# A mixture-of-experts layer around attention: when token rows are scattered, and which engine fills two attention buffers

## The chip, the cores and the metric

The kernel runs on one core of one Trainium2 chip. The metric is device time in microseconds for one execution. The core has five engines that run their own instruction streams: TensorE (PE, with its weight loads shown as PEld), VectorE (DVE), ScalarE (ACT), GpSimd (POOL) and SyncE (SP), which here only starts DMAs. They meet through semaphores. Sixteen DMA engines move the data.

## The reference

The input is 16 sequences of 256 tokens of 128 numbers (4096 tokens). Three blocks follow one another, each on a layer norm of what came before:

```python
x = x + 0.5 * _L0_ffn_ref(_layernorm(x), gate_w, w1, w2, w3)
x = x + _L0_attn_ref(_layernorm(x), WQ, WK, WV, WO)
x = x + 0.5 * _L0_ffn_ref(_layernorm(x), gate_w, w1, w2, w3)
```

The feed-forward block has 8 experts; each token goes to the two with the largest gate logits, and takes `w2(silu(w1 x) * (w3 x))` of both, weighted by a softmax over these two. The attention is causal, with 16 heads of 8 numbers.

## The kernel before

**Tiles and sets.** The 4096 tokens are 32 token tiles of 128, in 8 groups of 4. For the first feed-forward block they are cut into three sets of `RT[0..2]` token tiles that begin at `R0[0..2]`. For each set the kernel works out, from the gate logits of the set's tokens, a row for each of the two choices of each token (`places`, `rows_of_tokens`), so that tokens of one expert lie together. `scatter(s, t, ks)` on POOL writes the split rows `xs` of a token tile to these rows of `sorted_x[s]` in HBM, one indirect DMA for each of the two choices. `sorted_x[s]` has been filled with zeros before by `fill(s)` on SP's queue.

**Units.** The experts then work through `sorted_x[s]` in expert tiles of 256 rows, which the text calls units. Set s has `NT[s]` of them, and `U_TILE[s]` is its first. The first block has units 0 to 52 (`U_SECOND` is 53). For a unit, SP loads it with a transposing DMA (`load`, ring of `D_XT` = 6 buffers), PE multiplies it (`tile_up`), ACT takes the silu (`hidden`), DVE the product, ACT and DVE split it in two halves (`hidden_high`, counted by `hi_done`, and `low_part`), PE multiplies again (`tile_down`, counted by `y_ready`), ACT copies out (`y_copy`, ring of 4 buffers `yb`) and SP stores (`store`). PE's order is down of unit n, then up of unit n+3 (`LAG` = 3). `gather` on POOL brings the results back to the tokens, and `add` on DVE adds them to X.

**Queues.** SP issues in program order on one queue (q1 in the profile). In the loop over `k` in SP's `experts`, step k issues the loads that are due, then `store` of unit k - 3. A load of unit k + 6 waits for the up product of unit k (`h3_ready`). The first load of set s waits until all its scatters have landed (`scattered[s]`), and `second_set` places the loads of a later set from step `Y_TILE[s] - 2` on, three units a step.

**Start.** DVE takes the layer norm's sums (`statistics`: BN_STATS, BN_AGGR, 4 tiles each) group by group; POOL works out `r_rstd` and `r_shift` (`route_norm`); ACT normalises and splits; DVE writes the low half (`rows_low`); PE transposes and multiplies by the gate. In between, DVE runs the selection of a set's experts, a chain of small instructions (`highest`, `second`, `places`, `rows_of_tokens`, the last of which writes `row`). POOL begins to scatter after its last `route_norm`.

**Toward attention.** Near the end of the third set, `first_groups` on PE, ACT and DVE begins the attention of the first two groups: DVE `attention_norm` and `normalise`, POOL `layer_norm`, PE `x_transpose` and projections. The keys and queries lie in `zc`, which also serves as landing buffer of the expert weights (`wstage`) at the start, and must hold zeros and ones outside the key rows (`key_columns` on POOL). The values lie in `vaug`, which must be zero but for a column of ones (`value_columns` on POOL). `masks` makes the causal masks on POOL. SP writes the keys to `zc` in `stack`.

Of the kernel before, what the change touches and what calls it, by code (L numbers as in the profile page):

```python
# [29 lines left out]
F32 = mybir.dt.float32  # L30
# [29 lines left out]
R0 = (0, 8, 19, 0, 16)  # L60
RT = (8, 11, 13, 16, 10)
# [37 lines left out]
def build_macaron(nc, x_in, w_up1, w_up3, w_down, w_small, out, batches):  # L99
# [8 lines left out]
    with ctx:  # L108
# [26 lines left out]
        zeros = sb("zeros", [P, 2 * D], F16)  # L135
        bounds = sb("bounds", [P, E, ETILES], F32)
# [11 lines left out]
        r_stats = sb("r_stats", [P, 4, TILES, 6], F32)  # L148
        r_meanvar = sb("r_meanvar", [P, 4, TILES, 2], F32)
        r_var_eps = sb("r_var_eps", [P, 4, TILES], F32)  # L150
        r_rstd = sb("r_rstd", [P, 4, TILES], F32)
        r_shift = sb("r_shift", [P, 4, TILES], F32)
# [157 lines left out]
        vaug_set = sem("vaug_set")  # L310
        out_done = sem("out_done")
# [15 lines left out]
        CONSTS = 23  # L327
# [47 lines left out]
        GATHERS = ([(0, t, k) for t in range(RT[0]) for k in range(2)],  # L375
# [46 lines left out]
        def _(sp):  # L422
# [19 lines left out]
            fill(2)  # L442
# [69 lines left out]
            def first_groups(k):  # L512
                if k == U_SECOND - LAG - 1:
                    keep_products(0, 0)
                if k == U_SECOND - LAG:
                    sp.wait_ge(consts, CONSTS)
                    for half in range(2):
# [42 lines left out]
        def _(pool):  # L560
# [27 lines left out]

            def masks():
                ps.memset(causal[:, :, :], 0.0).then_inc(consts, 1)  # L590
                ps.memset(causal_t[:, :, :], 0.0).then_inc(consts, 1)
                pool.wait_ge(consts, 21)
# [4 lines left out]

            ONES = struct.unpack("<f", struct.pack("<HH", 0x3C00, 0x3C00))[0]

            def key_columns():  # L600


                pool.wait_ge(w_lo, 13)
                for par in range(2):
                    for side, value in ((0, 0.0), (1, ONES)):
                        ps.memset(zc[:, par, side].rearrange("p a b -> p (a b)").bitcast(F32), value)\
                            .then_inc(consts, 1)

            def value_columns():

                ps.memset(vaug[:, :], 0.0).then_inc(vaug_set, 1)
                pool.wait_ge(vaug_set, 1)
                ps.memset(vaug[:, :, :, :, DK:DK + 1], 1.0).then_inc(vaug_set, 1)
# [30 lines left out]

            def scatter(s, t, pace=None, ks=range(2)):
# [88 lines left out]
        def _(act):  # L734
# [17 lines left out]
            def normalise_first(g):  # L752
# [4 lines left out]
                for t in range(TILES):  # L757
                    s_.activation(r_xn[:, g % 2, t, :], X[:, (TILES * g + t) * D:(TILES * g + t + 1) * D], ACT.Identity,
                                  bias=r_shift[:, g % 4, t:t + 1], scale=r_rstd[:, g % 4, t:t + 1])\
# [181 lines left out]
            def first_groups(slot):  # L941
# [7 lines left out]
                if slot == first + 3:  # L949
                    act.wait_ge(vaug_set, 2)  # L950
# [40 lines left out]
        def _(dve):  # L991
# [220 lines left out]
            dve.wait_ge(x_loaded[0], 16)  # L1212
            statistics(0, 0, 0)
            dve.wait_ge(x_loaded[1], 16)
            statistics(0, 1, 1)
            for g in range(GROUPS):
                if g + 2 < GROUPS:
                    dve.wait_ge(x_loaded[g + 2], 16)
                    statistics(0, g + 2, (g + 2) % 4)
# [11 lines left out]
                rows_low(0, g)  # L1231
                if g == 3:
# [147 lines left out]
            def paced_adds(p, unit):  # L1380
                for d, (s, t, k) in enumerate(GATHERS[p]):
                    if k == 1 and unit == gather_unit(p, d) + LAG:
# [85 lines left out]
        def _(pe):  # L1468
# [400 lines left out]
            for k in range(AHEAD):  # L1869
                score_products(1, 1, k, None, score_banks(k), 1)  # L1870
                score_masks(score_banks(k))
                if k == 1:
                    pe.wait_ge(vaug_set, 2)
# [54 lines left out]
```

## Time and profile before

| | |
|---|---|
| median of three runs | 609.02 us (607.7 to 610.31) |
| the profiled execution's own time | 608.14 us |
| its span, first to last instruction | 606.4 us |
| PE, DVE, ACT, POOL busy | 83%, 76%, 62%, 49% of the span |
| mean granted TensorE clock | 0.975 of full speed |
| bytes moved by DMA | 71.18 MB, 117 GB/s over the span |

The profiled execution took 1.7 us more than its span, for what lies around the first and last instruction. It is 0.9 us under the median. The shares are means over stages with different limits, so the argument has to be made stage by stage: start (0 to 58 us), first feed-forward block (58 to 184), attention (184 to about 455), second feed-forward block.

### The profile page before, as it was taken

The numbers are of one execution on the slowest core, as the hardware profiler recorded it, in microseconds if no ns is written. First come the engines' busy times: TensorE is split into PE (matmuls) and PEld (weight loads), VectorE is DVE, ScalarE is ACT, GpSimd is POOL, SyncE is SP. The second block draws the span as 40 slices with busy tenths as digits, with TensorE's granted clock in tenths as the row PEclk, the third lists the DMA queues.
The fourth block names the chain that finished last, engine by engine and source line by source line (L and its number), as shares of the span: only waits on it lengthen the run. The fifth ranks groups of instructions, "written<-read, shape, count | busy, mean of one in ns | idle before, by whom it ended". The sixth has DMA issues, their size and how long they took to land.

```text
span 606.4 us, 17848 instructions
## 1 busy us (share of the span) xinstructions
PE 503.5 (83%) x6291; PEld 383.2 (63%) x6291; DVE 461.7 (76%) x1096; ACT 373.2 (62%) x691; POOL 295.7 (49%) x341
## 2 busy tenths in 40 slices
PE   1432999999687888989899998898888799999994
PEld 1321989888572445556555555565547689989983
DVE  4895666667878568988888889877537776688997
ACT  5881776666471355566666565565666567768884
POOL 7467777557642313333232331245460670377773
PEclk9999999999797789999999999999999999999998
DMA  9982777779534203735212121031014464574232
GB/s 278 323 260 78 166 166 178 173 144 166 103 98 129 63 19 107 207 114 166 89 38 76 46 71 37 7 122 34 32 42 93 120 166 117 142 184 119 72 88 62
DMA packets 126980, 71.18 MB, mean 117 GB/s; under 512 B 58288, under 2 KB 120496, under 8 KB 126896
## 3 DMA queue, kind: packets, MB, share of 16 engines
q1 hardware_dynamic: 119472, 54.82, 33.9%
q0 software_dynamic: 7424, 15.22, 10.2%
q8 instruction: 55, 0.90, 0.6%
q14 instruction: 29, 0.24, 0.1%
HBM read 19.40 MB, written 38.27 MB: 95 GB/s over the span
## 4 chain that ended last, share of the span: by engine, by line
PE 34%; DVE 23%; issue 4%; ACT 2%; DVEq 0%; ACTq 0%
DVE negmax L1275 10%; PE bank L1723 4%; PE bank L1713 4%; PE bank L1483 4%; PE bank L1485 4%; PE bank L1484 4%; DVE X L1174 3%; DVE pt L1157 3%; PE bank L1735 3%; PE bank L1764 2%; PE bank L1741 2%; PE bank L1614 2%; PE bank L1616 2%; PE bank L1622 2%; ACT pt L912 1%
## 5 line engine op out<-in xcount | busy, mean ns | idle before, releaser
L668 POOL DMA_INDIRECT yg<-sorted_y,row x116 | 118.8, 1024 | 138.6 <-PE bank L1741 80.2
L912 ACT ACTIVATE pt<-bank 128x768 f32<-128x768 f32 x128 | 103.8, 811 | 106.0 <-PE bank L1741 105.9
L1275 DVE TENSOR_REDUCE negmax<-bank 128x6 f32<-128x768 f32 x128 | 121.7, 954 | 38.2 <-PE bank L1723 37.2
L654 POOL DMA_INDIRECT sorted_x<-xs,row x116 | 119.3, 1028 | 52.3 <-issue 27.6
L1165 DVE SCALAR_TENSOR_TENSOR pt<-bank,pt 128x512 f32<-128x512 f32 x117 | 80.8, 690 | 63.4 <-PE bank L1485 42.0
L802 ACT ACTIVATE pt<-bank 128x512 f32<-128x512 f32 x117 | 69.8, 596 | 29.6 <-PE bank L1485 26.7
L1157 DVE TENSOR_TENSOR pt<-pt 128x512 f16<-128x512 f32 x117 | 79.7, 681 | 0.3 <-ACT pt L808 0.3
L808 ACT ACTIVATE pt<-pt 128x512 f16<-128x512 f32 x117 | 73.2, 626 | 1.0 <-DVE pt L1165 1.0
L1614 PE MATMUL bank<-w2h,pt 128*128 (+1 forms) x468 | 68.3, 219 | 3.0 <-ACT pt L808 2.8
L1713 PE MATMUL bank<-zc 63*128 63x128 f16 (+1 forms) x512 | 44.8, 255 | 28.3 <-DVE negmax L1275 23.9
L1616 PE MATMUL bank<-w2l,pt 128*128 (+1 forms) x468 | 67.2, 219 | 0.0
L815 ACT ACTIVATE yb<-bank 128x256 f32<-128x256 f32 x93 | 35.6, 383 | 42.3 <-DMA sorted_y<-yb 28.2
L1723 PE MATMUL bank<-causal,ident_b 128*128 128x256 bf16 x256 | 52.3, 288 | 0.0
L1713 PEld LDWEIGHTS bank<-zc 63*128 63x128 f16 x512 | 15.0, 95 | 58.4 <-DVE negmax L1275 46.2
L1614 PEld LDWEIGHTS bank<-w2h,pt 128*128 128x128 f16 x468 | 45.8, 98 | 8.3 <-issue 5.9
L1741 PE MATMUL bank<-causal_t,ident_b 128*128 128x256 bf16 x256 | 49.8, 277 | 0.0
L1483 PE MATMUL bank<-pt,w1h 128*128 128x256 f16 x154 | 42.7, 277 | 7.4 <-DMA pt<-sorted_x 7.3
L1622 PE MATMUL bank<-w2h,pt 128*128 (+1 forms) x468 | 45.7, 220 | 3.2 <-DVE pt L1157 3.0
L1616 PEld LDWEIGHTS bank<-w2l,pt 128*128 128x128 f16 x468 | 45.6, 98 | 2.6
L1735 PE MATMUL bank<-zc 64*128 64x256 f16 (+1 forms) x512 | 43.2, 246 | 3.6 <-ACT pt L912 3.6
L1764 PE MATMUL bank<-pt,vaug 128*32 128x256 f32 x512 | 42.6, 398 | 0.2 <-ACT ot L891 0.2
L1484 PE MATMUL bank<-pt,w1h 128*128 128x256 f16 x154 | 42.6, 276 | 0.0
(177 smaller groups left out, 1210.7 us busy)
## 6 DMA issues: line engine op xcount, KB each, us to landing
sorted_y<-yb SPq DMA_DIRECT2D x93, 128.0 KB
zc<-qk_rows SPq DMA_DIRECT2D x96, 64.0 KB
qk_rows<-qksplit SPq DMA_DIRECT2D x8, 512.0 KB, 2.7
sorted_x<-zeros SPq DMA_DIRECT2D x1, 2944.0 KB, 12.7
sorted_x<-zeros SPq DMA_DIRECT2D x1, 2560.0 KB, 21.1
sorted_x<-zeros SPq DMA_DIRECT2D x1, 2304.0 KB, 13.7
sorted_x<-zeros SPq DMA_DIRECT2D x1, 2176.0 KB, 10.1
X<-x_in SPq DMA_DIRECT2D x8, 256.0 KB, 5.0
```

The costliest lines, as they stand in the source:

```text
L654: ps.indirect_dma_start(out=sorted_x[s], out_offset=bass.IndirectOffsetOnAxis(ap=row[:, s, k, t:t + 1], axis=0), in_=xs[:, R0[s] + t, :], ...
L668: ps.indirect_dma_start(out=yg[:, a % D_YG, k, :], out_offset=None, in_=sorted_y[s], in_offset=bass.IndirectOffsetOnAxis(ap=row[:, s, k, t ...
L802: s_.activation(silu[:, n % D_H], bank[:, B_H1 + n % 2, :], ACT.Silu, scale=1.0 / WSCALE)\
L808: s_.activation(hidh[:, n % D_HID], prod[:, n % D_H], ACT.Copy).then_inc(hi_done, 1)
L912: s_.activation(pt[:, hg, (u % 2) * 768:(u % 2 + 1) * 768].rearrange("p (a n) -> p a n", a=2), bank[:, B_ST:B_ST + 2, 0:384], ACT.Exp, sca ...
L1157: v_.tensor_tensor(hidl[:, q], prod[:, n % D_H], hidh[:, q], ALU.subtract)\
L1165: v_.scalar_tensor_tensor(prod[:, n % D_H], bank[:, B_H3 + n % 2, :], 1.0 / WSCALE, silu[:, n % D_H], ALU.mult, ALU.mult).then_inc(prod_do ...
L1275: v_.tensor_reduce(negmax[:, q % 2, k], bank[:, b0:b0 + 2, 0:384].rearrange("p a (s k) -> p a s k", k=P), AX.X, ALU.max, negate=True).then ...
L1614: t_.matmul(dst[u], hidh[:, q, toks[u][c]], w2h[:, cols], start=u + c == 0, stop=False, skip_group_check=True)
L1616: t_.matmul(dst[u], hidh[:, q, toks[u][c]], w2l[:, cols], start=False, stop=False, skip_group_check=True)
L1713: t_.matmul(bank[:, b0 + a, qb * P:(qb + 1) * P + qb * P], zc[rows, par, 0, u, q0:q0 + P], zc[rows, par, 1, u, e * SEQ:q0 + P], start=qb = ...
L1723: last = t_.matmul(causal_ends(bank[:, b0 + a, :]), ident_b[:, :], causal[:, 0:2, :], start=False, stop=True, skip_group_check=True)
```

## The change

1. **Sets.** The first three sets have 8, 10 and 14 token tiles in place of 8, 11 and 13. With them the units of the sets are 15, 17 and 21 in place of 15, 18 and 20; the sum is the same.
2. **Statistics.** All eight groups' `statistics` stand before DVE's first selection chain; before, those of groups 6 and 7 stood behind it. Their buffers have eight places in place of four.
3. **Pace of scatters.** They run in pairs: in set 0 the pairs from the third to the seventh wait for gate products of PE (`rg_ready`); in sets 1 and 2 each pair from the third on waits until ACT has made the high half of a unit (`hi_done`), that of unit `(n - 4) * 2 // 3` for the n-th scatter counted from the start of set 1.
4. **Buffers.** `zc` and `vaug` are set by five DMAs on SP's queue from small SBUF rows (`blank_keys`, `blank_values`), in place of six POOL memsets. `fill(2)` and these five stand behind the load of unit 5. The masks are made right after the scatters.
5. **Gathers.** The early gathers of set 1 stand in the paced list behind those of set 0, with `layer_norm(0)` ahead of the last two and `layer_norm(1)` behind them.

```diff
-R0 = (0, 8, 19, 0, 16)
-RT = (8, 11, 13, 16, 10)
+R0 = (0, 8, 18, 0, 16)
+RT = (8, 10, 14, 16, 10)
...
-        GATHERS = ([(0, t, k) for t in range(RT[0]) for k in range(2)],
+        GATHERS = ([(s, t, k) for s, n in ((0, RT[0]), (1, EARLY - R0[1])) for t in range(n) for k in range(2)],
...
             fill(1)
-            fill(2)
...
+            def blank_keys():
+
+                sp.wait_ge(consts, 18)
+                sp.wait_ge(w_lo, 13)
+                for par in range(2):
+                    for side, what in ((0, zeros), (1, ones_h)):
+                        sp.dma_start(zc[:, par, side].rearrange("p a b -> p (a b)").rearrange("p (n c) -> p n c", c=2 * D),
+                                     what[:, :].unsqueeze(1).broadcast_to([P, 16, 2 * D])).then_inc(zc_set, 16)
+
+            def blank_values():
+                row_of = value_row[:, :, :].rearrange("p a b -> p (a b)")
+                sp.dma_start(vaug[:, :, :, :, :].rearrange("p a b c d -> p (a b c d)").rearrange("p (n c) -> p n c", c=2 * D),
+                             row_of.unsqueeze(1).broadcast_to([P, 16, 2 * D])).then_inc(vaug_set, 16)
...
                             load(s, i)
+                            if s == 0 and i == D_XT - 1:
+                                fill(2)
+                                blank_keys()
+                                blank_values()
...
+            def head_pace(n):
+
+                if 4 <= n <= 12 and n % 2 == 0:
+                    pool.wait_ge(rg_ready, 2 + n // 2)
+
+            def unit_pace(n):
+
+                if n >= 4 and n % 2 == 0:
+                    pool.wait_ge(hi_done, done((n - 4) * 2 // 3, D_H))
...
             for g in range(GROUPS):
-                route_norm(0, g, g % 4)
-            for s in range(SECOND):
-                for t in range(RT[s]):
-                    scatter(s, t)
+                route_norm(0, g, g)
+            for t in range(RT[0]):
+                scatter(0, t, head_pace)
+            for t in range(RT[1]):
+                scatter(1, t, unit_pace)
+            for t in range(RT[2]):
+                scatter(2, t, lambda n: unit_pace(2 * RT[1] + n))
+            masks()
             for d, (s, t, k) in enumerate(GATHERS[0]):
                 pool.wait_ge(y_ready, done(gather_unit(0, d), D_HID))
                 gather(s, t, [k])
-            key_columns()
-            layer_norm(0)
-            value_columns()
+                if d == 21:
+                    layer_norm(0)
             layer_norm(1)
-            masks()
-            for t in range(EARLY - R0[1]):
-                gather(1, t)
...
+            for g in range(4):
+                statistics_first(g)
             for g in range(GROUPS):
-                if g + 2 < GROUPS:
-                    dve.wait_ge(x_loaded[g + 2], 16)
-                    statistics(0, g + 2, (g + 2) % 4)
...
                 rows_low(0, g)
+                if g < 2:
+                    statistics_first(4 + g)
+                if g == 2:
+                    statistics_first(6)
+                    statistics_first(7)
```

SP's queue around the first loads. Before (`pt` holds the buffers of the loads):

```order
L432 DMA sorted_x<-zeros 128x36x256
L432 DMA sorted_x<-zeros 128x40x256
L449 DMA_TRANSPOSE pt<-sorted_x 128x2x256 x10
L454 DMA sorted_y<-yb 128x2x128
L449 DMA_TRANSPOSE pt<-sorted_x 128x2x256
```

And of the change, at the same place:

```order
L434 DMA sorted_x<-zeros 128x34x256
L450 DMA_TRANSPOSE pt<-sorted_x 128x2x256 x6
L434 DMA sorted_x<-zeros 128x42x256
L464 DMA zc<-zeros 128x16x256
L464 DMA zc<-ones_h 128x16x256
L464 DMA zc<-zeros 128x16x256
L464 DMA zc<-ones_h 128x16x256
L469 DMA vaug<-value_row 128x16x256
L450 DMA_TRANSPOSE pt<-sorted_x 128x2x256 x4
L455 DMA sorted_y<-yb 128x2x128
```

The loads of units 6 to 9 and the store of unit 0 moved behind a fill of `sorted_x[2]` and five new DMAs.

DVE's first instructions (BN_STATS and BN_AGGR with x4 are one group's statistics, the TENSOR_TENSOR is `rows_low`). Before:

```order
L1000 SCALAR_TENSOR_TENSOR wsl<-wsmall_f,wsh 128x520
L1030 BN_STATS r_stats<-X 128x6 x4
L1035 BN_AGGR r_meanvar<-r_stats 128x2 x4
L1030 BN_STATS r_stats<-X 128x6 x4
L1035 BN_AGGR r_meanvar<-r_stats 128x2 x4
L1030 BN_STATS r_stats<-X 128x6 x4
L1035 BN_AGGR r_meanvar<-r_stats 128x2 x4
L1048 TENSOR_TENSOR xs<-r_xn,xs 128x4x128
```

And of the change:

```order
L1018 SCALAR_TENSOR_TENSOR wsl<-wsmall_f,wsh 128x520
L1048 BN_STATS r_stats<-X 128x6 x4
L1053 BN_AGGR r_meanvar<-r_stats 128x2 x4
L1048 BN_STATS r_stats<-X 128x6 x4
L1053 BN_AGGR r_meanvar<-r_stats 128x2 x4
L1048 BN_STATS r_stats<-X 128x6 x4
L1053 BN_AGGR r_meanvar<-r_stats 128x2 x4
L1048 BN_STATS r_stats<-X 128x6 x4
L1053 BN_AGGR r_meanvar<-r_stats 128x2 x4
L1066 TENSOR_TENSOR xs<-r_xn,xs 128x4x128
```

A fourth group's statistics stands ahead of the first `rows_low`; five of the eight stand before the second one, and all eight before the first chain.

POOL between the scatters and the attention, before (the memsets are `key_columns` and `value_columns`, `var_eps` and `rstd` are `layer_norm`):

```order
L654 DMA sorted_x<-xs,row 5120x256 x26
L668 DMA yg<-sorted_y,row 128x128 x16
L606 MEMSET zc 128x2048 x4
L619 TENSOR_SCALAR var_eps<-meanvar 128x4
L621 TENSOR_TENSOR rstd<-var_eps,minus_half 128x4
L611 MEMSET vaug 128x4096
L613 MEMSET vaug 128x128
L619 TENSOR_SCALAR var_eps<-meanvar 128x4
```

And of the change:

```order
L672 DMA sorted_x<-xs,row 5376x256 x28
L615 MEMSET causal 128x512
L616 MEMSET causal_t 128x512
L618 AFFINE_SELECT causal<-causal 128x512
L620 AFFINE_SELECT causal_t<-causal_t 128x512
L686 DMA yg<-sorted_y,row 128x128 x22
L627 TENSOR_SCALAR var_eps<-meanvar 128x4
L629 TENSOR_TENSOR rstd<-var_eps,minus_half 128x4
L686 DMA yg<-sorted_y,row 128x128 x2
```

The large memsets are gone from beside the first `layer_norm`; the masks moved ahead, and two gathers and the second `layer_norm` follow.

## Rows read from the trace of the kernel before

**Rows 1.** A window (us): busy (xinstructions) of PE, PEld, DVE, ACT, POOL; clock, DMA share, GB/s.

```profile
58.00:68.00 10.00, 9.59 (x90) 8.26 (x91) 4.65 (x8) 5.49 (x11) 7.80 (x8) 1.00 0.63 156
```

**Rows 2.** Timeline, DVE, start: start us, us, instruction [idle before <-releaser].

```profile
11.23 0.69 DVE L1048 TENSOR_TENSOR xs<-r_xn,xs 128x512 f16<-128x512 f32 x1 [2.26 <-ACT xs L768]
...
18.99 0.22 DVE L1080 TENSOR_REDUCE top<-logit 128x8 f32<-128x64 f32 x1
...
25.01 0.17 DVE L1125 TENSOR_SCALAR row<-rowf 128x16 int32<-128x16 f32 x1
25.10 0.86 DVE L1030 BATCH_NORM_STATS2 r_stats<-X 128x6 f32<-128x128 f32 x4
...
54.83 0.38 DVE L1142 TENSOR_SCALAR weight<-top 128x13 f32<-128x13 f32 x1
61.24 0.69 DVE L1165 SCALAR_TENSOR_TENSOR pt<-bank,pt 128x512 f32<-128x512 f32 x1 [6.03 <-PE bank L1485]
```

**Rows 3.** Timeline, POOL, start: the first and the sixteenth scatter.

```profile
32.94 1.25 POOL L654 DMA_INDIRECT sorted_x<-xs,row  x1 [1.98 <-issue]
...
53.02 0.95 POOL L654 DMA_INDIRECT sorted_x<-xs,row  x1 [0.30 <-issue]
```

**Rows 4.** Timeline, SP's queue: issues.

```profile
20.55 10.56 SPq L432 DMA_DIRECT2D sorted_x<-zeros  x2
55.27 13.07 SPq L449 DMA_TRANSPOSE pt<-sorted_x  x10
...
83.74 4.86 SPq L449 DMA_TRANSPOSE pt<-sorted_x  x3
...
122.23 3.80 SPq L449 DMA_TRANSPOSE pt<-sorted_x  x3
...
173.80 0.33 SPq L463 DMA_DIRECT2D qk_rows<-qksplit  x1
...
177.11 8.35 SPq L475 DMA_DIRECT2D zc<-qk_rows  x12
```

**Rows 5.** DMA issues of 20 to 45 us: KB, us from issue to landing.

```profile
sorted_x<-zeros SPq DMA_DIRECT2D x1, 2560.0 KB, 21.1
sorted_x<-zeros SPq DMA_DIRECT2D x1, 2304.0 KB, 13.7
```

**Rows 6.** DMA rate of 20 to 45 us, 40 equal slices.

```profile
GB/s 272 311 288 256 380 410 397 400 390 349 350 371 326 335 341 351 345 352 345 352 338 339 333 335 328 312 320 315 292 305 261 294 287 282 312 210 72 46 52 59
```

**Rows 7.** Timeline, PE: first unit.

```profile
58.41 0.39 PE L1483 MATMUL bank<-pt,w1h 128*128 128x256 f16 x1 [7.26 <-DMA pt<-sorted_x]
...
61.42 0.27 PE L1483 MATMUL bank<-pt,w1h 128*128 128x256 f16 x1
```

**Rows 8.** Timeline, ACT: copies of units 3, 7 and 27, high half of unit 29.

```profile
70.53 0.38 ACT L815 ACTIVATE yb<-bank 128x256 f32<-128x256 f32 x1 [0.21 <-PE bank L1622]
...
78.45 0.38 ACT L815 ACTIVATE yb<-bank 128x256 f32<-128x256 f32 x1 [0.21 <-PE bank L1622]
...
120.54 0.38 ACT L815 ACTIVATE yb<-bank 128x256 f32<-128x256 f32 x1 [0.47 <-PE bank L1622]
...
121.69 0.62 ACT L808 ACTIVATE pt<-pt 128x512 f16<-128x512 f32 x1
...
127.25 0.38 ACT L815 ACTIVATE yb<-bank 128x256 f32<-128x256 f32 x1 [0.42 <-PE bank L1622]
```

**Rows 9.** Timeline, POOL and DVE, around the attention's first norms.

```profile
159.66 3.50 POOL L611 MEMSET vaug<- 128x4096 f32 x1
...
159.72 4.09 DVE L1016 TENSOR_SCALAR xn<-X,meanvar,rstd 128x128 f32<-128x128 f32 x4 [0.28 <-POOL rstd L621]
...
174.81 2.27 DVE L1016 TENSOR_SCALAR xn<-X,meanvar,rstd 128x128 f32<-128x128 f32 x4
```

**Rows 10.** Timeline, PE, same place.

```profile
163.87 1.12 PE L1479 MATMUL bank<-ident,xn 128*128 128x128 f32 x4 [5.75 <-DVE xn L1016]
```

**Rows 11.** The page's DMA issues: KB each, us to landing.

```profile
qk_rows<-qksplit SPq DMA_DIRECT2D x8, 512.0 KB, 2.7
```

More of the change, by code:

```diff
@@ L22 @@
-import struct
 from contextlib import ExitStack
@@ L135, in build_macaron @@
         zeros = sb("zeros", [P, 2 * D], F16)
+        ones_h = sb("ones_h", [P, 2 * D], F16)
+        value_row = sb("value_row", [P, 2 * D // 32, 32], F32)
         bounds = sb("bounds", [P, E, ETILES], F32)
@@ L146, in build_macaron @@
         xl = sb("xl", [P, 2, GTOK], F16)
[L148 to L152, printed above, removed]
+        r_stats = sb("r_stats", [P, GROUPS, TILES, 6], F32)
+        r_meanvar = sb("r_meanvar", [P, GROUPS, TILES, 2], F32)
+        r_var_eps = sb("r_var_eps", [P, GROUPS, TILES], F32)
+        r_rstd = sb("r_rstd", [P, GROUPS, TILES], F32)
+        r_shift = sb("r_shift", [P, GROUPS, TILES], F32)
         r_xn = sb("r_xn", [P, 2, TILES, D], F32)
@@ L310, in build_macaron @@
         vaug_set = sem("vaug_set")
+        zc_set = sem("zc_set")
         out_done = sem("out_done")
@@ L325, in no_use @@
             eng.sem_inc(count, 1)
-        CONSTS = 23
+        CONSTS = 22
         block = ctx.enter_context(nc.Block())
@@ L516, in first_groups @@
                     sp.wait_ge(consts, CONSTS)
+                    sp.wait_ge(zc_set, 64)
                     for half in range(2):
@@ L587, in routing_constants @@
                                  base=-1, pattern=[[1, E], [-1, E]], channel_multiplier=0).then_inc(consts, 1)
+                ps.memset(ones_h[:, :], 1.0).then_inc(consts, 1)
+                ps.memset(value_row[:, :, :], 0.0).then_inc(consts, 1)
+                pool.wait_ge(consts, 17)
+                ps.memset(value_row[:, :, DK:DK + 1], 1.0).then_inc(consts, 1)
             def masks():
@@ L591, in masks @@
                 ps.memset(causal_t[:, :, :], 0.0).then_inc(consts, 1)
-                pool.wait_ge(consts, 21)
+                pool.wait_ge(consts, 20)
                 ps.affine_select(out=causal[:, :, :], in_=causal[:, :, :], compare_op=ALU.is_ge, fill=NEG,
@@ L596, in masks @@
                                  base=0, pattern=[[0, 4], [1, P]], channel_multiplier=-1).then_inc(consts, 1)
[L598 to L613, printed above, removed]
             def layer_norm(n):
@@ L949, in first_groups @@
                 if slot == first + 3:
-                    act.wait_ge(vaug_set, 2)
+                    act.wait_ge(vaug_set, 16)
                     v_copy(0, 0)
@@ L1210, in weight_low, with statistics_first @@
                                             ALU.mult, ALU.subtract).then_inc(w_lo, 1)
[L1212 to L1215, printed above, removed]
+            def statistics_first(g):
+                dve.wait_ge(x_loaded[g], 16)
+                statistics(0, g, g)
+            for g in range(4):
+                statistics_first(g)
             for g in range(GROUPS):
-                if g + 2 < GROUPS:
-                    dve.wait_ge(x_loaded[g + 2], 16)
-                    statistics(0, g + 2, (g + 2) % 4)
                 if g >= 2:
@@ L1381, in paced_adds @@
                 for d, (s, t, k) in enumerate(GATHERS[p]):
-                    if k == 1 and unit == gather_unit(p, d) + LAG:
+                    if k == 1 and s != 1 and unit == gather_unit(p, d) + LAG:
                         add(s, t)
@@ L1872, in _ @@
                 if k == 1:
-                    pe.wait_ge(vaug_set, 2)
+                    pe.wait_ge(vaug_set, 16)
                     pe.wait_ge(y_copied, done(U_SECOND - 1, D_Y))
```

2 lines of the change are left out of this document (1 added, 1 removed).

## The prediction

> **What bounds the kernel now.** I read the page first for the shares, then ten-microsecond windows, which show that the first feed-forward block has PE busy nearly without a gap from 58 us on (9.59 of the first 10 us) [rows 1], and then the timelines of each engine up to 58 us and around 160 us, where PE has its two long gaps. The reader is to see three places.
>
> *The start.* PE's first unit begins at 58.41 us, and what ended PE's wait was its load [rows 7]. The load was issued at 55.27 [rows 4], when the sixteenth scatter, begun at 53.02, had landed [rows 3]: 2.25 us from a scatter's beginning to the load behind it, 3.14 from that issue to PE. The first scatter began at 32.94 [rows 3] although its rows had been written by about 25.2 [rows 2]: POOL still owed the norms of groups 6 and 7, whose statistics stand behind DVE's chain [rows 2]. So the chain is: DVE order, POOL norms, sixteen scatters (22.33 us from the first to the first load), load, PE.
>
> *The queue.* SP's transfers run one behind another. The fills of sets 1 and 2 were issued together at 20.55, two issues in 10.56 us [rows 4], and landed 13.7 and 21.1 us after their issue [rows 5]. The second, 2560 KB, came 7.4 us and the short time between the two issues, some 8 us, behind the first: 2.62 MB at about 330 GB/s, which is also the rate of the queue then [rows 6]. Two fills at the same time side by side would have landed near together.
>
> *The attention's first norm.* PE stood still for 5.75 us until `xn` was there at 163.87 [rows 10]. DVE's four `normalise` took 4.09 us beside POOL's memset of `vaug` of 3.50, and the same four took 2.27 later, without it [rows 9].
>
> **The change part by part.** All times are those of the profiled execution, 608.14 us, 0.9 under the median.
>
> *Statistics first.* DVE was idle 2.26 us before the first `rows_low` [rows 2]; one of the two moved groups' statistics fits there, the other pushes the chain back. A group costs 0.86 us and a little for its sums [rows 2]; since DVE also waited a little for the second group's logits before 18.99, I take 0.5 us. The rows of set 0 are then there at 25.7. POOL's norms, which no longer wait for groups 6 and 7, end before that. The first scatter began after 1.98 us in which nothing shown was awaited [rows 3]; if that belongs to the first scatter it starts at 27.6, if not at 26.0. I take 26.7, and keep 26.0 and 27.6 for the range. The new waits for `rg_ready` fall due by about the time POOL arrives, so 0 for them, up to 1 us if gate products are late. First load 26.7 + 22.3 = **49.0**, in place of 55.27. DVE is in the selection work of set 2 until 55.2 [rows 2], 0.5 less in the change since later waits take it up, and the first product of units needs it: 54.7 to 55 in place of 61.24. The front alone is worth **6.2 us**.
>
> *DMAs in place of memsets.* This is the large term. Behind the load of unit 5, SP issues `fill(2)` (42 x 128 rows of 512 bytes: 2.75 MB), four halves of `zc` (1.05 MB each) and `vaug` (2.10 MB): 9.04 MB. Only then come the loads of units 6 to 9 and the stores. Loads take about 1.25 us each to issue (10 in 13.07 [rows 4]), so the first fill goes out at 49.0 + 7.5 = 56.5. The queue's rates lie mostly between 290 and 410 GB/s while it is full [rows 6]; 9.04 MB at 350 are 25.8 us. Ten scatters that POOL may still send before its pace stops it (units 0 to 5 are done) are 0.65 MB, 2 us. The load of unit 6, already queued, then takes about 1.5: it is there at **86**. Before, PE began the up product of unit 6 as ACT copied unit 3, at 70.3 [rows 8]. So unit 6 is **15.7 us later than before**, the front's gain already in it. PE has six loaded units for 12 us of cover, and stands still for about 22. Bounds: at 410 GB/s 22.0 us and no share for scatters give 80, and with an early first scatter 79.5 (+9); no row shows a transfer from SBUF to SBUF of this kind, so it might also be 290 GB/s, as in the slices with scatters before the drop [rows 6]: 31.2 us, 92 (+22). I take the middle since writes to SBUF, not HBM, are most of it, and the weights' rate of near 400 [rows 6] and the fills' of 330 lie on both sides.
>
> The Trainium skill ("DMA: Bandwidth & Descriptors", Where 436 GB/s comes from) puts the ceiling at 435 GB/s and says that transfers between SBUF and SBUF are bound by it; by an estimate from that page 9.04 MB take 20.8 us, and the total would be 5 us less. No row here reaches it.
>
> *Restart.* After its idle time PE's first matmuls took 0.39 to 0.42 us and later 0.27 [rows 7]: 13 matmuls by twice their pace, 1.3 us. After 22 us of idle time the same comes again: **+1.3**; 0 if the clock stays.
>
> *Pace.* The last two scatters of set 2 (n = 46, 47) wait for the high half of unit 28. With y(u) for the time at which ACT begins to copy unit u: a high half ends 1.8 us after ACT's copy two units back (121.69 + 0.62 against 120.54 [rows 8]), so at y(26) + 1.8; the last scatter begins 1.56 later (two waits of 0.30 and one scatter of 0.96) and its data allow the load 2.25 after that: y(26) + 5.6. Before, the load went out at 122.23, 1.7 after the copy at the same place [rows 4, 8]. It is 3.9 late, and the load before had 125.4 against PE's need at 127.0 [rows 8], 1.7 of slack: **+2.2**, 0 to 4, since SP's stores stand behind that waiting load too. For set 1 the same sum gives y(7) + 5.6 = 84.05 against 83.74 [rows 4, 8]: nothing, the load has to be there 3 us later.
>
> *Sets.* The sum of units is the same, so no work is added: 0.
>
> *Attention's norm.* Without the memset `normalise` takes 2.27: **-1.8**. POOL's `layer_norm(0)` stands behind a gather that waits for unit 42, and DVE's sums come at about the same time, so no more. The clock had already fallen in this gap and will again. The Trainium skill ("SBUF — State Buffer", Who interferes with whom) says that a DVE instruction in a mode that takes both ports and a GpSimd one exclude each other for the whole instruction; the trace agrees in that 1.8 of 3.5 us were lost, and the term would be 3.5 at most by it.
>
> *Masks.* They were done just before the keys were stacked at 177.11, but the copy of keys issued at 173.80 [rows 4] takes 2.7 us [rows 11], until 176.5: at most 0.6 us, taken as 0. *Gathers of set 1* move from beside PE's idle stretch into the paced list; their adds stay behind. 0, up to 1.
>
> Sum: 15.7 + 1.3 + 2.2 - 1.8 = +17.4: 608.1 + 17.4 = 625.5; with the median's 0.9, **626**.
>
> **The rivals.**
> - *The blanks are hidden* (faster). If the load of unit 6 passes the fills, or shares the engines with them fairly, PE keeps its units. For it: the DMA engines are busy 0.63 of the time at the start of this block [rows 1], so some room is left, and some 40 units lie between the fills and `zc`'s use. Against it: the two fills that landed one after another [rows 5]. Then 608.1 - 6.2 + 2.2 - 1.8 = 602.3. It decides once unit 6's load lands before 64. Chance 0.12.
> - *The hold is real but short.* SBUF to SBUF runs at twice the rate seen, or SP's load comes up among the last pieces: 13 us for the 9 MB, unit 6 at 73, +3, with the small terms +4 to +7: 612 to 615. No row speaks for it. Chance 0.09.
> - *The hold is longer*: SBUF to SBUF slower than HBM writes, or the stores stay behind and fill ACT's ring of four: above 640. Chance 0.06.
> - *Scatters are not earlier*, since the first is held by something other than the norms: then the front's 6.2 are missing from every case: main case 632, hidden case 608.5. I give it one in ten inside the other cases.
> - The forecast: 0.73, with its own range 616 to 636.
>
> **How the numbers follow.** 612 to 640 leaves out the hidden case and the long hold. A measurement of this kernel tells about 0.5% (3 us) from no change. Faster 0.12, same 0.04 (hidden, with the front missing, and part of the short hold), slower 0.84.
>
> **What would show it.** First scatter at 26 to 28 us, first load near 49, DVE's first unit product near 55. A gap of PE of about 20 us that ends with a load, at 80 to 92, with the DMA engines full through it and POOL's scatters stopped in it. A small gap at unit 32 behind a load that waited for scatters. `normalise` at about 2.3 us in all places. It is wrong if PE's gap at unit 6 is missing, that is, if the six new transfers don't stand ahead of the load.

## The result, and the profile after

| | before | changed |
|---|---|---|
| median | 609.47 us (10 runs) | 633.42 us (9 runs, 632.26 to 638.45) |
| ratio, 95% interval | | 1.0406 (1.038 to 1.0432) |
| the profiled execution, its span | 608.14, 606.4 us | 633.67, 631.9 us |
| mean granted TensorE clock | 0.975 | 0.954 |

The change costs 24 us; 626 with 612 to 640 was forecast. The hold is where it was forecast to be. SP's queue, timeline from 48 us:

```profile
48.90 7.85 SPq L450 DMA_TRANSPOSE pt<-sorted_x  x6
56.80 0.58 SPq L434 DMA_DIRECT2D sorted_x<-zeros  x1
57.49 8.12 SPq L464 DMA_DIRECT2D zc<-zeros  x1
65.66 5.22 SPq L464 DMA_DIRECT2D zc<-ones_h  x1
70.92 3.48 SPq L464 DMA_DIRECT2D zc<-zeros  x1
74.44 3.65 SPq L464 DMA_DIRECT2D zc<-ones_h  x1
78.13 3.56 SPq L469 DMA_DIRECT2D vaug<-value_row  x1
81.74 11.60 SPq L450 DMA_TRANSPOSE pt<-sorted_x  x4
...
149.40 3.81 SPq L450 DMA_TRANSPOSE pt<-sorted_x  x3
```

The first load goes out at 48.90, 6.4 us earlier than before [rows 4]. The fill is issued in 0.58 us, but each DMA behind it keeps SP for 3.5 to 8 us: the issues themselves wait for room in the queue. So SP reaches the load of unit 6 at 81.74, and even then the load is not first in the queue. In the list of DMA issues from 48 to 95 us (KB, us from issue to landing) the last of the five stands as:

```profile
vaug<-value_row SPq DMA_DIRECT2D x1, 2048.0 KB, 13.8
```

Issued at 78.13, it landed at about 91.9, and PE had its load 0.7 us later. PE's timeline, at its first unit, at unit 6, in set 2 and at the attention's norm:

```profile
52.63 0.39 PE L1505 MATMUL bank<-pt,w1h 128*128 128x256 f16 x1 [1.76 <-DMA pt<-sorted_x]
...
92.67 0.39 PE L1505 MATMUL bank<-pt,w1h 128*128 128x256 f16 x1 [26.72 <-DMA pt<-sorted_x]
...
152.01 0.28 PE L1505 MATMUL bank<-pt,w1h 128*128 128x256 f16 x1 [1.66 <-DMA pt<-sorted_x]
...
189.72 0.66 PE L1501 MATMUL bank<-ident,xn 128*128 128x128 f32 x4 [2.22 <-DVE xn L1034]
```

PE stands still for 26.72 us before unit 6, and a load ends it. The windows of that stretch (columns as in [rows 1]; in the last one the fill has landed and the scatters are nearly done, so most of what moves goes from SBUF to SBUF):

```profile
57.00:93.00 36.00, 9.28 (x103) 8.21 (x102) 6.44 (x10) 6.80 (x14) 8.27 (x8) 0.66 1.03 280
66.00:92.00 26.00, 0.00 (x0) 0.00 (x0) 0.63 (x2) 0.37 (x1) 2.38 (x2) 0.54 1.04 286
71.00:91.00 20.00, 0.00 (x0) 0.00 (x0) 0.00 (x0) 0.00 (x0) 0.00 (x0) 0.50 1.04 288
```

The DMA engines are busy all through it (share 1.03), at 280 GB/s. POOL's timeline shows the first scatter, and the pace that stops the scatters in the hold:

```profile
26.34 1.33 POOL L672 DMA_INDIRECT sorted_x<-xs,row  x1 [2.89 <-DVE row L1143]
...
67.77 0.96 POOL L672 DMA_INDIRECT sorted_x<-xs,row  x1 [0.31 <-issue]
95.56 0.96 POOL L672 DMA_INDIRECT sorted_x<-xs,row  x1 [26.82 <-ACT pt L826]
```

How late the kernel is can be followed by work that both kernels do. In the changed kernel, ACT's copies of units 6 and 29, then DVE's first product of units, first statistics and norm of the attention, and first row maxima:

```profile
100.20 0.38 ACT L833 ACTIVATE yb<-bank 128x256 f32<-128x256 f32 x1 [0.21 <-PE bank L1644]
...
150.39 0.38 ACT L833 ACTIVATE yb<-bank 128x256 f32<-128x256 f32 x1 [0.54 <-PE bank L1644]
...
55.46 0.69 DVE L1183 SCALAR_TENSOR_TENSOR pt<-bank,pt 128x512 f32<-128x512 f32 x1 [0.69 <-PE bank L1507]
...
185.53 0.86 DVE L1025 BATCH_NORM_STATS2 stats<-X 128x6 f32<-128x128 f32 x4
...
188.33 1.33 DVE L1034 TENSOR_SCALAR xn<-X,meanvar,rstd 128x128 f32<-128x128 f32 x4 [0.28 <-POOL rstd L629]
...
209.86 1.82 DVE L1297 TENSOR_REDUCE negmax<-bank 128x6 f32<-128x768 f32 x2 [0.61 <-PE bank L1745]
```

Of before, the same copies, statistics and row maxima:

```profile
76.47 0.38 ACT L815 ACTIVATE yb<-bank 128x256 f32<-128x256 f32 x1 [0.21 <-PE bank L1622]
...
125.06 0.38 ACT L815 ACTIVATE yb<-bank 128x256 f32<-128x256 f32 x1 [0.51 <-PE bank L1622]
...
156.91 0.87 DVE L1007 BATCH_NORM_STATS2 stats<-X 128x6 f32<-128x128 f32 x4
...
184.63 0.96 DVE L1275 TENSOR_REDUCE negmax<-bank 128x6 f32<-128x768 f32 x1 [0.62 <-PE bank L1723]
```

| place | changed less before, us |
|---|---|
| first product of units | -5.8 |
| unit 6 on PE (before 70.3 as in the prediction) | +22.4 |
| copy of unit 6 | +23.7 |
| copy of unit 29 | +25.3 |
| attention's first statistics | +28.6 |
| first row maxima | +25.2 |
| end of the span | +25.5 |

The distance is reached by 210 us; the remaining 422 us keep the distance.

### The profile page after: what moved, and what is told of

Same layout as the page of the kernel before. It is cut to its first block, busy times and chain, and to the rows that moved or that the text cites. A ratio compares the mean times of both kernels' runs of the same rounds, so it can differ in the third digit from the quotient of the medians.

```text
span 631.9 us, 17863 instructions
## 1 busy us (share of the span) xinstructions
PE 510.4 (81%) x6291; PEld 385.6 (61%) x6291; DVE 458.1 (72%) x1096; ACT 373.9 (59%) x691; POOL 288.2 (46%) x338
## 4 chain that ended last, share of the span: by engine, by line
PE 31%; DVE 23%; issue 4%; ACT 2%; DVEq 0%; ACTq 0%
DVE negmax L1297 11%; PE bank L1745 4%; PE bank L1505 4%; PE bank L1507 4%; PE bank L1506 4%; PE bank L1735 4%; DVE X L1192 3%; DVE pt L1175 2%; PE bank L1757 2%; PE bank L1638 2%; PE bank L1636 2%; PE bank L1763 2%; PE bank L1786 2%; PE bank L1644 1%; ACT pt L930 1%
## 5 line engine op out<-in xcount | busy, mean ns | idle before, releaser
L672 POOL DMA_INDIRECT sorted_x<-xs,row x116 | 122.4, 1056 | 87.9 <-ACT pt L826 39.8
L820 ACT ACTIVATE pt<-bank 128x512 f32<-128x512 f32 x117 | 69.8, 597 | 56.1 <-PE bank L1507 54.7
L1505 PE MATMUL bank<-pt,w1h 128*128 128x256 f16 x154 | 43.1, 280 | 30.4 <-DMA pt<-sorted_x 30.3
L1507 PE MATMUL bank<-pt,w3l 128*128 128x256 f16 x154 | 43.2, 280 | 0.0
L1505 PE MATMUL bank<-pt,w3h 128*128 128x256 f16 x154 | 43.2, 280 | 0.0
```

Source lines behind the costliest of these rows:

```text
L672: ps.indirect_dma_start(out=sorted_x[s], out_offset=bass.IndirectOffsetOnAxis(ap=row[:, s, k, t:t + 1], axis=0), in_=xs[:, R0[s] + t, :], ...
L1505: t_.matmul(dst, ah, bh, start=True, stop=False)
```

## The experiments

The theory is that of the prediction: the front gives about 6 us, and the six transfers ahead of unit 6 cost about three times that. The main rival for the size was that the new waits or the early gathers cost much of it. The first four kernels take the change apart.

**Statistics alone.** Before, with item 2.

```diff
-            dve.wait_ge(x_loaded[0], 16)
-            statistics(0, 0, 0)
-            dve.wait_ge(x_loaded[1], 16)
-            statistics(0, 1, 1)
+            for g in range(4):
+                statistics_first(g)
...
+                if g < 2:
+                    statistics_first(4 + g)
+                if g == 2:
+                    statistics_first(6)
+                    statistics_first(7)
```

> The kernel before with item 2 alone: all statistics ahead of the first chain, eight buffers. Theory: first scatter near 26.4, first unit product near 55.5 in place of 61.2, and PE's later work follows it without giving it back: 602 to 604. Rival (the early start is given back at later waits, since stores and loads bind in the block): 607 to 609.

Measured: 604.07 us, ratio 0.9878 (0.985 to 0.9906), 6.8 us faster than before in the same group of runs (610.88). PE's first unit comes at 52.65, as in the changed kernel. The front's gain reaches the end in full.

**Items 1 to 3.** Sets, statistics and pace; the buffers and gathers stay as before.

```diff
-R0 = (0, 8, 19, 0, 16)
-RT = (8, 11, 13, 16, 10)
+R0 = (0, 8, 18, 0, 16)
+RT = (8, 10, 14, 16, 10)
...
+            for t in range(RT[0]):
+                scatter(0, t, head_pace)
+            for t in range(RT[1]):
+                scatter(1, t, unit_pace)
+            for t in range(RT[2]):
+                scatter(2, t, lambda n: unit_pace(2 * RT[1] + n))
```

> The kernel before with new sets, the statistics first and the paced scatters, but zc and vaug set by POOL memsets, the fill of set 2 and the early gathers where they were. Theory: no hold at unit 6; the front's 6 us are gained and up to 3 given back at the start of set 2, so 603 to 607. Rival (the pace): most of the 24 us loss is here, 620 or more.

Measured: 608.74 us, ratio 0.9984 (0.9962 to 1.0006). Sets and pace take back 4.7 of the 6.8 us; 603 to 607 was expected. The waits from 45 to 215 us (us in total, times, longest) show two for loads on PE and POOL held by `hi_done` 6 times:

```profile
PE bank L1500 <- DMA pt<-sorted_x: 4.7, 2, 2.8
...
POOL sorted_x L664 <- ACT pt L821: 8.6, 6, 5.9
```

One of the two, 1.9 us, is the wait before the first unit, which the kernel with the statistics alone has too. The other is the start of set 2. PE's timeline there, and a window behind it:

```profile
124.12 0.39 PE L1500 MATMUL bank<-pt,w1h 128*128 128x256 f16 x1 [2.83 <-DMA pt<-sorted_x]
```

```profile
125.00:130.00 5.00, 5.00 (x32) 3.98 (x31) 1.29 (x2) 2.04 (x5) 1.28 (x2) 0.53 0.78 108
```

After this gap PE's unit products began 0.21 us apart until 129.64, against 0.11 later: the granted clock was near the lower of its two levels (1.2 and 2.4 GHz), and these 5.5 us of work would have taken about half at the higher one. So the gap costs about 2.8 us, and the clock behind it about as much again.

**Item 4 alone.** Before, with the five DMAs in place of the POOL memsets and `fill(2)` behind load 5. Only the masks stay where they were.

```diff
             fill(1)
-            fill(2)
...
+                            if s == 0 and i == D_XT - 1:
+                                fill(2)
+                                blank_keys()
+                                blank_values()
...
-            key_columns()
             layer_norm(0)
-            value_columns()
```

> The kernel before with item 4 alone: the fill of set 2 and the five new DMAs behind the load of unit 5, no memsets of zc and vaug on POOL. Theory (the load of unit 6 stands behind six transfers in SP's queue): they go out near 63 us and hold the queue for 36 us as in the changed kernel, so PE idles 26 us at unit 6, which begins at about 99 in place of 70.3; with the attention's norm earlier by 2 to 3 us the time is 634 to 638. Rival (the new waits of the scatters make most of the loss): they are absent here, so the time is under 620.

Measured: 642.85 us, ratio 1.0523 (1.0489 to 1.0558), +32 us, more than the whole change and more than the 634 to 638 expected. PE, whose expected gap was 26 us, waited longer:

```profile
105.13 0.39 PE L1507 MATMUL bank<-pt,w1h 128*128 128x256 f16 x1 [33.85 <-DMA pt<-sorted_x]
```

Here no pace stops the scatters, which move data in the same stretch (34 between 63 and 105 us, against 8 between 57 and 93 in the changed kernel). So the sign and the place are item 4's. Whether pace helps inside the hold is tested by the kernel without it, below.

**The six transfers from ACT's queue.** The changed kernel, with `fill(2)` and the five DMAs issued by ACT behind its part of units 0 to 2, so that SP's loads have nothing ahead of them.

```diff
             for i in range(LAG):
                 ahead(i, 0, U_SECOND)
+            s_.dma_start(sorted_x[2].rearrange("(t p) d -> p t d", p=P),
+                         zeros[:, :].unsqueeze(1).broadcast_to([P, rows[2] // P, 2 * D])).then_inc(zeroed[2], 16)
...
+                    s_.dma_start(zc[:, par, side].rearrange("p a b -> p (a b)").rearrange("p (n c) -> p n c", c=2 * D),
...
-                                fill(2)
-                                blank_keys()
-                                blank_values()
```

> The changed kernel with the same six transfers issued from ScalarE's queue, behind its part of units 0 to 2. The same bytes at the same time. Theory (order in SP's queue): the load of unit 6 passes them, so PE's gap there shrinks from 27 us to under 10; ScalarE may lose some us by issuing, and all loads are slower while both queues move; 605 to 622. Rival (the DMA engines are simply full for 9 MB, whatever the queue): the gap stays 20 us or more and the time near 633.

Measured: 629.23 us, ratio 1.03 (1.0269 to 1.0332). SP's loads did pass the bulk: ten were issued from 48.50 on in 15.43 us, and PE's waits for loads fell to 4.9 us. But the time is above the expected 605 to 622, and a gap stayed, for another reason than a load. ACT's timeline (ACTq is its issuing side):

```profile
59.34 0.62 ACT L822 ACTIVATE pt<-pt 128x512 f16<-128x512 f32 x1
59.45 10.32 ACTq L891 DMA_DIRECT2D zc<-zeros  x1
69.81 3.57 ACTq L891 DMA_DIRECT2D zc<-ones_h  x1
73.41 3.04 ACTq L891 DMA_DIRECT2D zc<-zeros  x1
76.47 3.16 ACTq L891 DMA_DIRECT2D zc<-ones_h  x1
79.67 3.63 ACTq L894 DMA_DIRECT2D vaug<-value_row  x1
83.40 0.38 ACT L829 ACTIVATE yb<-bank 128x256 f32<-128x256 f32 x1 [23.44 <-issue]
```

And PE's:

```profile
85.02 0.26 PE L1643 MATMUL bank<-w2h,pt 128*128 x1 [21.60 <-ACT pt L822]
```

ACT could not compute while it issued: five issues took 23.8 us, and PE, with its loads there, waited 21.60 us for ACT. In both kernels the engine that issues the bulk in one piece is held by it. Two things are told apart here that were one in the prediction: a load behind bulk in its own queue, and an engine stuck in the issue.

**Less in the hold, and less at a time.** Three kernels from the changed one. In the first, `fill(2)` stands behind `fill(1)` as before and the five DMAs (6.29 MB) stay:

```diff
             fill(1)
+            fill(2)
...
-                                fill(2)
                                 blank_keys()
                                 blank_values()
```

> The changed kernel with the fill of set 2 back behind the fill of set 1; only the five DMAs to zc and vaug (6.29 of 9.04 MB) stay behind the load of unit 5. Theory (hold in proportion to bytes at 290 GB/s): the hold shrinks by about 9.5 us, so unit 6 begins near 83 in place of 92.7 and the time is 622 to 625. Rival (a fixed cost of the new SBUF to SBUF transfers, the fill adds nothing): 630 or more.

Measured: 624.63 us, ratio 1.0232 (1.0185 to 1.0278). PE's timeline:

```profile
83.66 0.39 PE L1505 MATMUL bank<-pt,w1h 128*128 128x256 f16 x1 [17.20 <-DMA pt<-sorted_x]
```

From the first of the DMAs (57.12) to unit 6 are 26.5 us; in the changed kernel, from its fill at 56.80, 35.9. 2.75 MB more cost 9.4 us: 293 GB/s at the margin. The hold follows the bytes, as expected (unit 6 near 83, 622 to 625 us).

In the second, the five DMAs are cut into four pieces each, one piece in each of steps 1 to 20 of SP's loop:

```diff
+                if 1 <= k <= 20:
+                    blank_piece(k - 1)
...
+                             src.unsqueeze(1).broadcast_to([P, 4, 2 * D])).then_inc(count, 16)
```

> The changed kernel with the fill of set 2 back behind that of set 1, and each of the five DMAs cut in four, one piece for each of the steps 1 to 20 of SP's unit loop. The same bytes, 0.9 us of queue per piece (1.8 for vaug). Theory: no long hold; each load and store comes at most 1 to 2 us later, and the six-deep ring hides most: 603 to 612. Rival (bytes in this block cost their time on the path, whatever their order): 620 or more.

Measured: 618.62 us, ratio 1.0135 (1.0098 to 1.0173), above the 603 to 612 expected. In the third, the same pieces are issued by ACT, one behind each unit:

```diff
-            experts(0, U_SECOND)
-            experts(1, U_SECOND)
+            experts(0, U_SECOND, lambda slot: blank_piece(slot - LAG))
+            experts(1, U_SECOND, lambda slot: blank_piece(NT[0] + slot - LAG))
```

> The kernel with the five DMAs cut in twenty pieces, but each piece issued from ScalarE's queue behind its part of a unit, not from SP's; the fill of set 2 early. Same bytes in the same stretch as in the run with pieces on SP's queue (618.6 us). Theory (a store or load waits behind a piece in SP's own queue, and a queue of its own frees it): waits for stores fall from 38 us towards 14 to 20 and the time is 608 to 614. Rival (6.29 MB more in a stretch where the DMA engines are 0.75 busy cost their time whatever the queue): 616 or more.

Measured: 610.79 us, ratio 1.0003 (0.9978 to 1.0027). The waits of the second and third (in that order) from 45 to 215 us, ACT for its `yb` ring and PE for loads:

```profile
ACT yb L847 <- DMA sorted_y<-yb: 38.1, 23, 3.7
...
PE bank L1519 <- DMA pt<-sorted_x: 8.1, 4, 4.0
```

```profile
ACT yb L830 <- DMA sorted_y<-yb: 27.1, 16, 4.4
...
PE bank L1519 <- DMA pt<-sorted_x: 3.0, 3, 1.9
```

In SP's queue each piece stands between a store and the next load, and ACT waits for stores 23 times, 38.1 us; with the pieces in ACT's queue, each issued in 0.60 to 0.68 us, it waits 27.1 us, more than the 14 to 20 expected. Items 1 to 3, with the same sets and pace and none of these bytes, have 13.9 us of such waits. So both places of the bytes delay stores, and ACT's queue does it less: the same bytes cost 8 us less there.

**No pace.** The changed kernel without the new waits of scatters.

```diff
-                scatter(0, t, head_pace)
+                scatter(0, t)
...
-                scatter(1, t, unit_pace)
+                scatter(1, t)
...
-                scatter(2, t, lambda n: unit_pace(2 * RT[1] + n))
+                scatter(2, t)
```

> The changed kernel with none of the new waits of the scatters. Theory: the gap at unit 6 stays (scatters run on in it, so it may be 1 us longer), and the wait at the start of set 2 (1.7 us) goes: 629 to 633. Rival (the pace matters): 620 or less.

Measured: 631.32 us, ratio 1.0341 (1.0305 to 1.0377), 2 us less than the changed kernel, whose ratio begins at 1.038: a small gain, from two executions. PE's timeline:

```profile
96.65 0.39 PE L1505 MATMUL bank<-pt,w1h 128*128 128x256 f16 x1 [31.48 <-DMA pt<-sorted_x]
```

The gap is 4.8 us longer without the pace, where about 1 was expected, and the end is not later: pace earns 4.8 us in the hold and costs a little more than that elsewhere.

**The memsets in POOL's idle time.** If DMA bytes cost even when spread, the memsets might stay with POOL at better places. Before with item 2; half of `vaug` is set behind `routing_constants`, half ahead of the scatters, `zc` and the masks right behind the scatters.

```diff
             routing_constants()
+            value_columns(0)
             for g in range(GROUPS):
-                route_norm(0, g, g % 4)
+                route_norm(0, g, g)
+            value_columns(1)
             for s in range(SECOND):
                 for t in range(RT[s]):
                     scatter(s, t)
+            key_columns()
+            masks()
...
-            key_columns()
             layer_norm(0)
-            value_columns()
             layer_norm(1)
-            masks()
```

> The kernel before with item 2, and POOL's memsets kept on POOL but moved to where it idles: vaug in two halves around the first norms, zc and the masks right behind the scatters. Theory: the front's 6 us and 2 to 3 us at the attention's first norm: 599 to 602. Rival (the norm's gap is not the memset's): as with item 2 alone, 602 to 604, or worse if the early vaug memset delays the norms.

Measured: 597.67 us, ratio 0.979 (0.9764 to 0.9817), better than the 599 to 602 expected. POOL's and DVE's timelines:

```profile
23.49 1.80 POOL L611 MEMSET vaug<- 128x2048 f32 x1
...
110.76 7.06 POOL L606 MEMSET zc<- 128x2048 f32 x4
...
153.32 1.11 DVE L1017 TENSOR_SCALAR xn<-X,meanvar,rstd 128x128 f32<-128x128 f32 x4 [0.28 <-POOL rstd L621]
```

And PE's:

```profile
154.49 0.66 PE L1484 MATMUL bank<-ident,xn 128*128 128x128 f32 x4 [2.33 <-DVE xn L1017]
```

The four `normalise` take 1.11 us, against 4.09 beside the memset and 2.27 in the place that the prediction took for undisturbed [rows 9]. PE's gap is 2.33 us, against 5.75 [rows 10]. From the attention's statistics (150.51) to the first row maxima (172.95) are 22.4 us; in the kernel with the statistics alone it was 28.5 (151.35 to 179.86). These 6.1 us are nearly all of the 6.4 between the two medians. `normalise` itself is 3.0 of them. Another 2.3 lie between it and the second group's statistics: with the statistics alone PE came out of its gap at half pace (granted clock 0.60 and 0.72 over 155.3 to 160.3 and 160.3 to 165.3), here it went on at full speed (1.00 over 154.5 to 159.5). The last 0.8 lie in the second group, whose `normalise` took 2.27 there and 1.15 here.

**Pace, sets and gathers, one by one, on this kernel.** Pace with the old sets:

```diff
+            for t in range(RT[0]):
+                scatter(0, t, head_pace)
+            for t in range(RT[1]):
+                scatter(1, t, unit_pace)
+            for t in range(RT[2]):
+                scatter(2, t, lambda n: unit_pace(2 * RT[1] + n))
```

> The fastest kernel so far (statistics first, memsets in POOL's idle places, 597.7 us) with the new waits of the scatters, old sets. Theory (the pace delays the first loads of sets 1 and 2): 600 to 602, with PE waiting for a load at the start of set 2. Rival (the pace costs nothing, the sets do): 597 to 598.5.

New sets without pace:

```diff
-R0 = (0, 8, 19, 0, 16)
-RT = (8, 11, 13, 16, 10)
+R0 = (0, 8, 18, 0, 16)
+RT = (8, 10, 14, 16, 10)
```

> The same fastest kernel with the new sets of 8, 10 and 14 token tiles and no new waits. Theory (the sum of units is the same and the sets are free): 597 to 598.5. Rival (the sets make the loss that items 1 to 3 together showed beside item 2 alone, 4.7 us): 600 or more.

The early gathers of set 1 in the paced list:

```diff
-        GATHERS = ([(0, t, k) for t in range(RT[0]) for k in range(2)],
+        GATHERS = ([(s, t, k) for s, n in ((0, RT[0]), (1, EARLY - R0[1])) for t in range(n) for k in range(2)],
...
-            layer_norm(0)
+                if d == 19:
+                    layer_norm(0)
             layer_norm(1)
-            for t in range(EARLY - R0[1]):
-                gather(1, t)
```

> The same fastest kernel with the four early token tiles of set 1 gathered in the paced list behind set 0 and ahead of the attention's norms, old sets, no new waits. Theory (these gathers lay off the path and move off the path): 597 to 598.5. Rivals: 8 more gathers of 64 KB in the part where DMA engines are 0.9 to 1.0 busy delay stores and PE by 1 to 2 us: 599 to 600; or they free the first attention steps: 595 to 596.5.

Measured: 606.07 us, ratio 0.992 (0.9884 to 0.9955) with pace; 597.41, 0.978 (0.9747 to 0.9813) with the sets; 599.92, 0.9843 (0.9794 to 0.9892) with the gathers. Against 597.67 pace costs 8.4 us with the old sets (600 to 602 was expected), the sets nothing, the gathers 2.3 (about what these intervals can tell; nothing was expected of them, and their rival said 599 to 600). Of the gathers' cost 0.8 us is there at the attention's statistics (151.35 for 150.51), the rest behind them, where PE's gap was 3.12 us and the granted clock then 0.66 over 155 to 160. SP's timeline where set 1's first loads are issued, without pace and then with it:

```profile
74.04 4.48 SPq L454 DMA_DIRECT2D sorted_y<-yb  x5
78.64 4.56 SPq L449 DMA_TRANSPOSE pt<-sorted_x  x3
```

```profile
73.98 3.85 SPq L454 DMA_DIRECT2D sorted_y<-yb  x5
83.06 3.80 SPq L449 DMA_TRANSPOSE pt<-sorted_x  x3
```

With pace SP has issued its stores by 77.83 and then has nothing it may issue until the scatters of set 1 have landed. PE pays at 86.19, with 2.21 us of waiting for a load, and again behind it, where its unit products took 0.42 us until 90.00 (granted clock 0.58 over 86 to 90). The load of set 2 is late too (122.72 for 117.06), but PE waits for none there. The attention's statistics come at 157.28 in place of 150.51.

## Why the prediction was right, and where its sizes were off

| term | forecast, us | in the trace of the changed kernel |
|---|---|---|
| front | -6.2 | -5.8; alone -6.8 at the end |
| unit 6, front's gain already in it | +15.7 | +22.4 |
| restart | +1.3 | +1.3 (23.7 - 22.4) |
| pace, gathers (units 6 to 42) | +2.2 | +4.9 (28.6 - 23.7) |
| attention's norm | -1.8 | -3.4 (25.2 - 28.6) |
| sum | +17.4 | +25.2 |

*Front.* Right up to the load: first scatter at 26.34 (26.7), first load 48.90 (49.0). The first product came at 55.46 (54.7 to 55), and what it waited for was not DVE's selection work, as the sum had it, but PE's matmuls of unit 0, for 0.69 us.

*The hold.* The mechanism was right and is shown: it came back with item 4 alone (+32), shrank with the bytes, and with the spreading PE's waits for loads fell to 8.1 and 3.0 us. The term "9.04 MB at 350 GB/s are 25.8 us" was mis-sized. From the fill's issue to unit 6 are 35.9 us where the sum had 29.5. The engines moved 280 GB/s with a busy share of 1.03, a little under the slowest rate that the prediction allowed (290, unit 6 at 92; it was 92.67). What failed is the reason for taking the middle, that SBUF is quicker to write than HBM: the margin of 293 GB/s for the fill, and the 288 from 71 to 91 us with the fill landed, say that these transfers into SBUF were no quicker than the fill into HBM. The scatters were 8, not ten, and the six loads ahead took 7.85 us to issue, not 7.5. The Trainium skill's ceiling of 435 GB/s ("DMA: Bandwidth & Descriptors", Where 436 GB/s comes from) was not approached by any of them: with all engines busy they ran at 280 GB/s, 0.64 of it.

*Restart.* Right: after the gap PE's unit products took 0.39 and 0.42 us each and began 0.21 us apart, against 0.27 and 0.11 later.

*Pace.* The forecast of +2.2 was a wait of PE at the start of set 2 and nothing at set 1. Both are there: in items 1 to 3 the loads of set 1 are issued at 80.75, against 78.43 in the kernel with the new sets and no pace, and PE doesn't wait; those of set 2 at 120.33 against 114.25, and PE waits 2.83 us. What the sum left out is the slow stretch behind such a gap, about as dear as the gap; together the kernel loses 4.7 us. With the old sets, where set 1 is a tile longer, the wait is at set 1 and pace costs 8.4. No run has pace on the kernel with early memsets and new sets, so how much of 8.4 against 4.7 is the sets' is not shown. In the changed kernel PE waits only 1.66 us at set 2, and the clock stayed (1.00 over 150 to 160). The rest of the 4.9 I can't place wait by wait: it holds the gathers, and the small waits of ACT and DVE.

*Gathers.* 0 to 1 was forecast; 2.3 alone, most of it behind the attention's norm.

*Attention's norm.* "Without the memset `normalise` takes 2.27" rested on a row [rows 9] that was itself slowed: the masks' memsets ran there on POOL. Alone it takes 1.11, with the gathers moved beside it 1.33. So "`normalise` at about 2.3 us in all places" did not come. "The clock had already fallen in this gap and will again" was true, but later: after the gap of 2.22 us PE's first transposes took 0.66 us, not the 1.12 of [rows 10], and only from 191.1 to 194.5 did its products take 0.39 to 0.42 (granted clock 0.57 over 191 to 195). After a gap as long, 2.33, the kernel with the early memsets ran on at 0.22 and 0.27 us a matmul. Why the one fell and the other didn't stays open. Beside the memset of 3.50 us `normalise` lost 3.0 us (4.09 - 1.11). That agrees with the Trainium skill ("SBUF — State Buffer", Who interferes with whom), by which a DVE instruction in a mode that takes both ports and a GpSimd one shut each other out; the bound of 3.5 that I worked out from it was nearer than my 1.8.

*The account of the 24 us*, in medians: statistics -6.8, sets and pace +4.7, gathers about +2.3; so item 4 is the rest, +23.8, its gain at the norm included. With the buffers set by POOL in idle time, and pace and gathers as in the change, no kernel was run. A sum gives 606.07 + 2.3 = 608.4 with the cost of pace on the old sets, or 597.41 + 4.7 + 2.3 = 604.4 with that on the new ones. By these estimates the six transfers in one piece cost 25 to 29 us over it, and the five alone, spread, 10 to 14 in SP's queue and 2.4 to 6 in ACT's. The parts need not add exactly: item 4 alone costs 32. Its gap is 7.1 us longer than the changed kernel's; unpaced scatters account for 4.8 of that, by the kernel without pace, and the rest is not shown.

*The rivals.* The hidden case fell with the gap at unit 6. The short hold fell by the measured rate. Of the long hold the slower rate was there (92.67), but not the total: without the norm's gain of 3.4 us it would still be under 640, and ACT waited for stores in its ring about as long as before (22.0 us against 20.8, from 45 to 215). That scatters are not earlier fell with the first scatter.

So the place, the order and the sign were right, and the sizes in part by luck: the hold and the pace were together 9.4 us too small, and the norm, where the place taken for quiet was not quiet, gave 1.6 back.

The best version is the change's statistics with the memsets in POOL's idle time: 597.67 us, or 597.41 with the new sets, 2.1% and 2.2% under before.

## What to carry to other kernels

A bulk transfer has no free place merely because DMA engines have room on average. Here, ahead of a load, it delayed the load by its bytes over the rate, and whichever engine issued it stood still for most of that time. Cut it in pieces and issue them from a queue that nobody waits for, or leave the work to an engine that is idle anyway. Before moving a memset off an engine, look for idle time of that engine earlier in the program, and price what it disturbs from a place where nothing runs beside it. A pace on an early producer must be checked at every consumer, and a short wait of PE there is to be priced with the slow stretch that may follow it: 2.83 us of waiting cost 4.7.

## What the runs showed of the hardware that was not expected

- Issuing is not free when the queue is full: the first DMA behind a 2.75 MB fill kept SP for 8.12 us and ACT for 10.32, and ACT computed nothing meanwhile. A quarter of one of the five (256 KB), issued on its own later, took SP or ACT mostly 0.6 to 0.7 us.
- Loads in one queue passed the bulk in another: with the bulk on ACT's, ten loads on SP's were issued in 15.43 us and PE waited only 4.9 us for loads.
- Setting SBUF from small SBUF rows went at 288 GB/s with all engines busy, no faster than the fill of HBM (293 at the margin).
- The same four DVE instructions took 1.11, 2.27 or 4.09 us, by what POOL did beside them.
- A gap of PE of 2 to 3 us sometimes took the granted clock down and sometimes not. Behind gaps of 2.06 and 2.21 (pace with old sets), 2.22 (the change), 2.83 (items 1 to 3) and 3.12 us (the gathers) unit products took 0.42 us, at once or within 2 us, for some 3 to 6 us; behind one of 2.33 (early memsets) they stayed at 0.27. The gap's length alone does not tell these apart.
